# Second layer's q and k weights centred per head on chip, and VectorE's head multiplications moved

### What does this kernel compute?

```python
def _ln(z, scale=None):
    m = jnp.mean(z, axis=-1, keepdims=True)
    v = jnp.mean(jnp.square(z - m), axis=-1, keepdims=True)
    y = (z - m) * jax.lax.rsqrt(v + EPS)
    return y if scale is None else y * scale
# second layer
qkv = xn @ w_qkv + b_qkv
qkv = qkv.reshape(B, N, 3, NH, HD).transpose(2, 0, 3, 1, 4)
q, k, v = (qkv[0], qkv[1], qkv[2])
q = _ln(q, g_q)          # per head, over HD = 18
k = _ln(k, g_k)
attn = jax.nn.softmax(jnp.einsum('bhqd,bhkd->bhqk', q, k) * HD ** (-0.5), axis=-1)
...
```

### Which lines change?

For the second layer, VectorE subtracts from the q and k columns of the raw weights (and of the bias) the mean of each head's 18 columns, once, before the weights are split. q and k then leave the product already centred: `head_norm` goes, and ScalarE copies q and k from PSUM instead (`keep_qk`). GpSimd multiplies the scale of q's heads by the gains (`rg`), so VectorE multiplies twice per tile and not three times. These multiplications stand behind `low_y` in both slots, and no longer between or behind the two `low_p`.

```diff
+                centred = l == 1 and name == "qkv"
+                if centred:
+                    sp.wait_ge(S["cbias_cent"], 5)
+                sp.dma_start(rawA[96:97, 2, lo:hi], cbias[:, :] if centred else io[Bi[name][l]].rearrange("(a n) -> a n", a=1))\
                     .then_inc(S["raw_qkv_in"], 16)
 
-                sp.dma_start(rawA[97:98, 2, lo:hi], biasL[:, BIAS[name][0]:BIAS[name][1]])\
+                sp.dma_start(rawA[97:98, 2, lo:hi], cbiasL[:, :] if centred else biasL[:, BIAS[name][0]:BIAS[name][1]])\
...
+                sp.dma_start(cbias[:, :], io[Bi["qkv"][1]].rearrange("(p n) -> p n", n=HD)).then_inc(S["g_in"], 16)
...
-        pool.wait_ge(S["g_in"], 32)
+        pool.wait_ge(S["g_in"], 48)
...
-            pool.tensor_tensor(rq[p][:, :], s2[p][:, :], half[:, 0:2 * H], ALU.pow).then_inc(S["qk_rstd"], 1)
+            previous(pool, S["qk_g"], t)
+            pool.tensor_tensor(rq[:, :], s2[p][:, :], half[:, 0:2 * H], ALU.pow).then_inc(S["qk_rstd"], 1)
+            pool.wait_ge(S["qk_rstd"], at(t + 1))
+            pool.tensor_tensor(rg[:, :, :], rq[:, 0:H].unsqueeze(2).to_broadcast([P, H, HD]),
+                               gg[:, :].unsqueeze(1).to_broadcast([P, H, HD]), ALU.mult).then_inc(S["qk_rg"], 1)
...
             previous(act, S["v_mm"], TILES * l)
+            if l:
+                act.wait_ge(S["wqkv_cent"], 3)
...
+                act.wait_ge(S["cbias_cent"], 3)
+                cast(cbiasH[:, :], cbias[:, :], S["cbias_cent"])
...
+        def keep_qk(t, p):
+
+            act.wait_ge(S["qk_mm"], at(t + 1))
+            previous(act, S["qk_g"], t - 1 - TILES)
+            cast(qks2[p][:, :, :, :], bF[:, 0:2, 0:D].rearrange("p a (h d) -> p a h d", h=H), S["qk_cent"])
...
+            if entry == 1:
+                keep_qk(t + 2, 0)
...
             turned_o(t)
             if entry is not None:
+                keep_qk(t + 2, 0)
                 split_v(t + 2, 0)
...
             turned_o(t + 1)
             if entry is not None:
+                keep_qk(t + 3, 1)
                 split_v(t + 3, 1)
...
+        def centre_weights():
+
+            dve.wait_ge(S["raw_qkv_in"], 16 * 14 * 2)
+            groups = [rawA[0:n, k, 0:2 * D].rearrange("p (g d) -> p g d", d=HD) for n, k in ((P, 0), (P, 1), (96, 2))]
+            means = [wmean[0:n, k, :] for n, k in ((P, 0), (P, 1), (96, 2))]
+            for w, m in zip(groups, means):
+                i = dve.tensor_reduce(m, w, AX.X, ALU.add)
+            i.then_inc(S["wqkv_cent"], 1)
+            dve.wait_ge(S["wqkv_cent"], 1)
+            for m in means:
+                i = dve.tensor_scalar(m, m, 1.0 / HD, None, ALU.mult)
+            i.then_inc(S["wqkv_cent"], 1)
+            dve.wait_ge(S["wqkv_cent"], 2)
+            for w, m in zip(groups, means):
+                i = dve.tensor_tensor(w, w, m.unsqueeze(2).to_broadcast([m.shape[0], 2 * H, HD]), ALU.subtract)
+            i.then_inc(S["wqkv_cent"], 1)
+
+        def centre_bias():
+
+            dve.wait_ge(S["g_in"], 48)
+            dve.tensor_reduce(cmean[:, :], cbias[0:2 * H, :], AX.X, ALU.add).then_inc(S["cbias_cent"], 1)
+            dve.wait_ge(S["cbias_cent"], 1)
+            dve.tensor_scalar(cmean[:, :], cmean[:, :], 1.0 / HD, None, ALU.mult).then_inc(S["cbias_cent"], 1)
+            dve.wait_ge(S["cbias_cent"], 2)
+            dve.tensor_scalar(cbias[0:2 * H, :], cbias[0:2 * H, :], cmean[:, 0:1], None, ALU.subtract).then_inc(S["cbias_cent"], 1)
+            dve.wait_ge(S["cbias_cent"], 4)
+            dve.tensor_tensor(cbiasL[:, :], cbias[:, :], cbiasH[:, :].bitcast(F32), ALU.subtract).then_inc(S["cbias_cent"], 1)
+
         def weights_qkv(l):
+            if l:
+                centre_weights()
...
-        def head_norm(t, p):
-
-            u = t - TILES
-            z = bF[:, 0:2, 0:D].rearrange("p a (h d) -> p a h d", h=H)
-            heads = lambda a: a[:, :].rearrange("p (a h) -> p a h", a=2).unsqueeze(3).to_broadcast([P, 2, H, HD])
-            dve.wait_ge(S["qk_mm"], at(t + 1))
-            dve.tensor_reduce(s1[:, :].rearrange("p (a h) -> p a h", a=2), z, AX.X, ALU.add).then_inc(S["qk_sum"], 1)
-            dve.wait_ge(S["qk_sum"], at(u + 1))
-            dve.tensor_scalar(mu[:, :], s1[:, :], 1.0 / HD, None, ALU.mult).then_inc(S["qk_mean"], 1)
-            dve.wait_ge(S["qk_mean"], at(u + 1))
-            for a in range(2):
-                i = dve.tensor_tensor(qks2[p][:, a, :, :], z[:, a, :, :], heads(mu)[:, a, :, :], ALU.subtract)
-            i.then_inc(S["qk_cent"], 1)
...
         def head_norm_end(t, p):
             u = t - TILES
-            heads = lambda a: a[:, :].rearrange("p (a h) -> p a h", a=2).unsqueeze(3).to_broadcast([P, 2, H, HD])
-            dve.wait_ge(S["qk_rstd"], at(u + 1))
-            dve.tensor_tensor(qks2[p][:, 0, :, :], qks2[p][:, 0, :, :], heads(rq[p])[:, 0, :, :], ALU.mult)\
-                .then_inc(S["qk_unit"], 1)
+            dve.wait_ge(S["qk_rg"], at(u + 1))
             dve.wait_ge(S["k_turned"], at(t))
-            dve.tensor_tensor(qks[:, 1, :, 0:HD], qks2[p][:, 1, :, :], heads(rq[p])[:, 1, :, :], ALU.mult)
-            dve.wait_ge(S["qk_unit"], at(u + 1))
-            dve.tensor_tensor(qks[:, 0, :, 0:HD], qks2[p][:, 0, :, :], gg[:, :].unsqueeze(1).to_broadcast([P, H, HD]), ALU.mult)\
-                .then_inc(S["qk_g"], 1)
...
             norm_two(s, back, 0)
             aside(s, 1)
             split_v(t + 2, 0)
-            if entry == 1:
-                head_norm(t + 2, 0)
             low_y2(s, 0)
             low_v(t + 2, 0)
             if entry == 1:
...
             if entry is not None:
                 moments_one(s, entry, 2)
             low_p(t, 1)
-            head_norm_end(t + 1, 1)
             if entry is not None:
                 norm_one(s, entry, 2)
             normalise(t)
             if entry is not None:
                 low_y(t + 2)
+            head_norm_end(t + 1, 1)
             low_o(t)
-            if entry is not None:
-                head_norm(t + 2, 0)
             add_attention(s, back, 0)
             aside(s, 6)
             if entry is not None:
...
             if entry is not None:
                 moments_one(s, entry, 3)
             low_p(t + 1, 0)
+            low_p(t + 1, 1)
+            if entry is not None:
+                norm_one(s, entry, 3)
+            normalise(t + 1)
+            if entry is not None:
+                low_y(t + 3)
             if layout[1] is not None:
                 head_norm_end(t + 2, 0)
-            low_p(t + 1, 1)
-            if entry is not None:
-                norm_one(s, entry, 3)
-            normalise(t + 1)
-            if entry is not None:
-                low_y(t + 3)
             low_o(t + 1)
             if entry is not None:
-                head_norm(t + 3, 1)
                 split_v(t + 3, 1)
             add_attention(s, back, 1)
             if layout[1] is not None:
...
                 weights_w1(0)
             elif place == 1:
                 weights_w2(0)
+                centre_bias()
                 low_bias(1)
             else:
                 for m in range(3 * (place - 2), 3 * (place - 1)):
```

More of the change, by code:

```diff
@@ L136, in program @@
     gg = sb("gg", [P, HD])
+    cbias = sb("cbias", [3 * H, HD])
+    cbiasH = sb("cbiasH", [3 * H, HD], F32R)
+    cbiasL = sb("cbiasL", [3 * H, HD])
+    cmean = sb("cmean", [2 * H, 1])
+    rg = sb("rg", [P, H, HD])
     ys = [sb(f"ys{j}", [P, 3 * P]) for j in range(2)]
@@ L171, in program @@
     adab = shared[0:1, :]
+    wmean = shared[:, 0:6 * H].rearrange("p (k g) -> p k g", k=3)
     mask = sb("mask", [96, 2])
     *qks2, sq = (shared[:, 2 * a * D:2 * (a + 1) * D].rearrange("p (a h d) -> p a h d", a=2, h=H) for a in range(3))
-    s1 = sb("s1", [P, 2 * H])
     s2 = [sb(f"s2{j}", [P, 2 * H]) for j in range(2)]
-    mu = sb("mu", [P, 2 * H])
-    rq = [sb(f"rq{j}", [P, 2 * H]) for j in range(2)]
+    rq = sb("rq", [P, 2 * H])
     bF, bB, bM = (ctx.enter_context(nc.psum_tensor(f"bank{c}", [P, n, 512], F32)) for c, n in zip("FBM", (3, 3, 2)))
@@ L197, in program @@
         stats aggr scaled normed spread yTl v_r v_l maxed0 maxed1 shifted0 shifted1 pT_l0 pT_l1 recip onormed ospread oT_l
-        gated resid stats2 aggr2 scaled2 normed2 spread2 y2T_l gated2 resid2 qk_sum qk_mean qk_cent qk_var qk_unit
-        eps1 rstd1 eps2 rstd2 v_m qk_eps qk_rstd qk_g g_made stored
+        gated resid stats2 aggr2 scaled2 normed2 spread2 y2T_l gated2 resid2 qk_cent qk_var
+        eps1 rstd1 eps2 rstd2 v_m qk_eps qk_rstd qk_rg qk_g g_made stored
+        cbias_cent wqkv_cent
     """.split()}
@@ L278, in load_qkv_out @@
                     sp.dma_start(dst, src).then_inc(S["raw_qkv_in"], 16)
-                sp.dma_start(rawA[96:97, 2, lo:hi], io[Bi[name][l]].rearrange("(a n) -> a n", a=1))\
+                centred = l == 1 and name == "qkv"
+                if centred:
+                    sp.wait_ge(S["cbias_cent"], 5)
```

(28 more changed lines are left out.)

### What does the profiler show before the change?

The page is one execution under the profiler, slowest core; times in us unless marked ns, Lnnn a source line. Parts: engine busy times, 40 slices in busy tenths (PEclk is TensorE's granted clock), DMA queues, the critical chain, the costliest instruction groups (busy, mean ns, idle before and its releaser), DMA issues.

```text
span 801.2 us, 21956 instructions
## 1 busy us (share of the span) xinstructions
PE 685.6 (86%) x8507; PEld 596.3 (74%) x8507; DVE 570.6 (71%) x1340; ACT 351.6 (44%) x666; POOL 340.8 (43%) x492
## 2 busy tenths in 40 slices
PE   3984498999999999988678697989899898989787
PEld 1563366898999999888667695878788686878677
DVE  3547545787877878787578678788888888878540
ACT  1333324556556464665144254443525344453421
POOL 4000001534434342615457156484646575573504
PEclk9988659999999999998798786999989898989879
DMA  8060404000000000000020000000000000000000
GB/s 211 11 229 2 101 1 149 2 3 2 0 0 1 0 0 0 0 0 2 1 84 2 1 2 2 16 2 2 15 0 15 0 15 0 15 0 13 3 4 28
DMA packets 11191, 18.68 MB, mean 23 GB/s; under 512 B 2010, under 2 KB 9150, under 8 KB 11140
## 3 DMA queue, kind: packets, MB, share of 16 engines
q1 hardware_dynamic: 11140, 17.98, 7.6%
HBM read 15.59 MB, written 2.36 MB: 22 GB/s over the span
## 4 chain that ended last, share of the span: by engine, by line
PE 43%; DVE 15%; issue 8%; ACT 5%; POOL 5%; DVEq 0%; POOLq 0%; ACTq 0%
PE bankM L928 11%; PE bankF L765 9%; PE bankM L913 6%; PE bankB L856 3%; PE bankB L765 2%; PE bankB L771 2%; PE bankB L876 2%; DVE prob L1334 2%; PE bankF L790 2%; DVE mx L1328 2%; DVE ys L1240 2%; PE bankB L848 1%; DVE os L1374 1%; PE bankM L923 1%; POOL rq L379 1%
## 5 line engine op out<-in xcount | busy, mean ns | idle before, releaser
L913 PE MATMUL bankM<-y2T,W 128*128 128x256 f32 x1008 | 154.3, 297 | 8.4 <-ACT gl L585 7.6
L913 PEld LDWEIGHTS bankM<-y2T,W 128*128 128x128 f32 x1008 | 132.8, 195 | 12.1 <-ACT gl L585 10.0
L370 POOL TENSOR_SCALAR ve<-mv 128x1 f32<-128x1 f32 x64 | 18.1, 283 | 229.5 <-DVE mv L1228 227.7
L395 POOL TENSOR_TENSOR hl<-gl,hh 128x256 fp32r<-128x256 f32 x144 | 108.5, 753 | 12.0
L765 PE MATMUL bankF<-Wqkv,yT 128*128 128x288 f32 x672 | 104.2, 309 | 7.9 <-DVE yT L1264 7.6
L765 PEld LDWEIGHTS bankF<-Wqkv,yT 128*128 128x128 f32 x672 | 97.3, 199 | 11.0 <-issue 10.8
L928 PE MATMUL bankM<-W2h,hh 128*128 128x288 f32 x288 | 103.9, 361 | 0.0
L928 PE MATMUL bankM<-W2l,hh 128*128 128x288 f32 x288 | 90.7, 315 | 0.0
L928 PE MATMUL bankM<-W2h,hl 128*128 128x288 f32 x288 | 90.2, 313 | 0.0
L379 POOL TENSOR_TENSOR rq<-s,half 128x32 f32<-128x32 f32 x16 | 89.1, 5566 | 1.3
L393 POOL TENSOR_SCALAR hh<-gl 128x256 fp32r<-128x256 f32 x144 | 60.8, 422 | 60.2 <-issue 47.7
(11 more groups left out here) (126 smaller groups left out, 1426.3 us busy)
## 6 DMA issues: line engine op xcount, KB each, us to landing
rawC<-in_L_cond_w_dram SPq DMA_DIRECT2D x2, 1296.0 KB
X<-in_x_dram SPq DMA_DIRECT2D x4, 576.0 KB, 8.4
rawA<-in_L_cond_w_dram SPq DMA_DIRECT2D x4, 576.0 KB
out_dram<-X SPq DMA_DIRECT2D x16, 144.0 KB, 1.7
X<-in_L_cond_ada_w_dram SPq DMA_DIRECT2D x2, 648.0 KB
rawA<-in_L_cond_w_mod_dram SPq DMA_DIRECT2D x2, 648.0 KB
rawA<-in_L_cond_qkv_w_dram SPq DMA_DIRECT2D x2, 432.0 KB
rawA<-in_L_cond_w_dram SPq DMA_DIRECT2D x6, 144.0 KB
```

Of the source, the lines that this page charges most:

```text
L370: pool.tensor_scalar(ve[n][:, :], mv[n][:, 1:2], EPS, None, ALU.add).then_inc(eps_sem, 1)
L395: pool.tensor_tensor(hl[:, c, :], gl[:, c % 3, :], hh[:, c, :].bitcast(F32), ALU.subtract)\
L913: i = pe.matmul(bM[:, c % 2, 0:2 * P], W1[:, a, c * P:(c + 1) * P], y2T[:, b, :], start=(n == 0), stop=(n == len(PASSES) - 1))
```

### How fast was the old version?

| What | us |
|---|---|
| median of 3 runs | 807.29 (802.9 to 807.87) |
| the profiled execution | 802.98 |
| its span in the profile | 801.2 |
| TensorE matmuls busy | 685.6 (86%) |
| VectorE busy | 570.6 (71%) |
| ScalarE busy | 351.6 (44%) |
| GpSimd busy | 340.8 (43%) |

### What did the forecast say?

The prediction took the second layer's steady steps to be bound by a chain mostly beside the change, with VectorE waiting for TensorE's projection. Its terms, +6.7 + 0.8 - 2 - 1.4 = +4 us, gave 811 us, between 803 and 817.

### Did it help?

The kernel now needs 1.1% more time.

The changed kernel took 811.79 us (median of 14 runs, 808.08 to 816.25), the kernel before 801.38 us (median of 14 runs, the 3 known ahead among them). The ratio is 1.0109, with an interval from 1.0087 to 1.013: about 8.7 us slower (0.0109 x 801.38). The two medians alone differ by 10.4 us, which is the interval's upper end; this text goes by the ratio.

A forecast was written before the change was run, and what follows sets the result against it.

The forecast's parts named there:

- The size of the centring: At the second layer's weight split: nine VectorE instructions of about 4.9 us, casts laid bare, VectorE and TensorE resuming 6.7 us later.
- the steady steps: Second layer's steady stage: removed VectorE work mostly becomes waiting for TensorE's attention projection; gain 0.3 us per step, 2 us over seven.
- The softmax chain as the way to the other side: Rival: 2.2 us less VectorE work per tile shortens this chain 1 us a tile over fourteen, about 797 us; faster chance 0.10.
- The wait for GpSimd's power where the second layer begins: VectorE's 5.89 us wait moves behind y's low parts; next norm's scale still queues behind the power, so only 1.4 us return.
- The start: At the kernel's start: the bias centring and one more load add about 0.8 us.
- The sum: Whole kernel: +6.7 weight centring, +0.8 start, -2 steady steps, -1.4 wait for the power, together +4 us.

### Why was the prediction right, and where it was off?

**The main cause.** The kernel became about 8.7 us slower (811.79 against 801.38 us, ratio 1.0109) because the one-time centring of the q and k weights was put in front of the weight split, where ScalarE, VectorE and TensorE all stand behind it. Without those nine instructions the kernel took 802.36 us (ratio 1.0013); with the same instructions moved to VectorE's waits in the second step it took 803.56 us (ratio 1.0026). So 7.7 of the 8.7 us are the centring (0.0109 - 0.0013, times 802 us), and 6.7 us (0.0109 - 0.0026) are its place and not its work; by the intervals each of the two is good to about 3 us.

**The size of the centring: right.** The prediction put 4.9 us for the nine instructions and 6.7 us for the delay, since the casts lose the VectorE work that hid them. In the trace the instructions run from 358.86 to 363.43 us (4.6 us), VectorE then waits 2.70 us for the casts instead of 0.56 us, and the step with the split grew from 54.82 to 61.61 us, by 6.8 us. TensorE resumes as much later: its products with the low parts of P start at 370.02 us against 360.05 us, and 3.35 us of that were there ahead of the centring (356.19 against 352.84 us at the step's first gate product).

**Nothing gained in the steady steps: right in kind, and the 2 us granted all the same were too much.** The prediction said that VectorE's reduction and subtractions fill a wait for the attention projection, so that taking them away leaves VectorE waiting. The row it read this from could not decide it: VectorE's next instruction started at 572.97 us, within 0.1 us both of the projection's end (572.93) and of the end of VectorE's own subtractions (573.03). The runs decide it. Five second-layer steps took 228.29 us before and 228.39 us after. With neither centring in, the new steps alone gave 802.9 us (ratio 1.0003). With the removed reduction and subtractions put back as dead work (same shapes, on a constant tile, the result unused) the changed kernel took 809.34 us (ratio 1.0121), no slower than without it. VectorE's waits for v's high part and for the projection grew from 12.5 to 49.2 us, by more than the 26.1 us that its busy time lost. The prediction's 0.3 us per step, from an earlier norm, are not seen: 0.1 us over five steps, the other way.

**The softmax chain as the way to the other side: did not happen.** The prediction's rival had the saved VectorE time shorten that chain by 1 us a tile, for 797 us. The run with neither centring (ratio 1.0003, 0.998 to 1.0027) and the one with the dead work rule it out.

**The wait for GpSimd's power where the second layer begins: mechanism right, gain smaller than put.** The prediction gave 1.4 us back there, since the multiplications would no longer wait, while the next norm's scale still stands behind the power. It does: the norm's second half waits 7.36 us for it. The turning of y did come 1.5 us earlier, counted from the start of the power (8.06 us behind it, 400.10 - 392.04, against 9.58 us, 391.87 - 382.29). The 14 q and k products behind it started 11.41 us after the power's start (403.45 - 392.04), before 12.25 us (394.54 - 382.29). But they took 3.34 us, where the kernel before took 2.10 us, at a mean granted clock of 0.59 against 1.00, and so ended 14.75 us behind the start of the power, against 14.35 us. The traces of all five other kernels with the new order show the same earlier start, 11.26 to 11.42 us, and products of 2.11 us (clock 1.00, without the weight centring) to 2.92 us (clock 0.69, with the centring in the second step), which end at 13.37 to 14.33 us. So the products start 0.8 to 1.0 us earlier, and the clock that they then get, one execution each, leaves between all of that and nothing.

**The start: not shown.** 0.8 us were put for the bias centring and the extra load. In the trace the four VectorE instructions and the cast take 0.98 us on the way to the split of v; without them the kernel took 813.66 us (ratio 1.0146, 1.0111 to 1.0181), so no gain can be seen, and whether there is a cost under 1 us stays open. The first stage, which holds all of it, took 167.42 us without the weight centring and 167.41 us with the dead work (bias centring in both), and 167.87 us without the bias centring.

**The sum.** Of the costs, 7.5 us together, the 6.7 us of the weight centring were right (6.8 us in the trace), and the 0.8 us at the start are shown by no run. The returns of 3.4 us taken off them (2 us from the steady steps, 1.4 us where the second layer begins) are the step that failed: with neither centring in, the kernel took 802.9 us, -1.6 to +2.2 us against the kernel before by its interval. That the forecast of 811 us still meets the median of 811.79 us is luck, two errors against each other: 4 us were added to 807.29 us, the median of three runs, and 14 runs put the kernel before at 801.38 us (two further series of it at 803.4 and 802.55 us). The measured difference is about twice the one forecast. About 1 us of it (8.7 - 7.7) is not assigned; the intervals of the runs are wider than that.

### What carries over to other kernels?

One-time work is paid by where it stands: in front of a split that two more engines wait for, 4.6 us of VectorE cost 6.8 us; the same instructions in the waits of an earlier step cost nothing that can be told from noise (a ratio of 1.0026, 0.9997 to 1.0055, against 1.0013, 0.998 to 1.0045, without them). Before granting a gain to work taken off an engine, look at what its next instruction starts on: here it started within 0.1 us of another engine's end, and the work taken away became a wait. Where the engine's own work ends at the same moment, as here, put the work back as dead work and see whether the time moves. When a wait is moved along a queue, look for what else stands in the same queue behind the slow instruction.

### What did the runs show of the hardware that was not expected?

TensorE's clock makes differences between single executions that look like effects of the change. The second batch of modulation products, near the start, is the plainest. The view is busy time by stretch (us, TensorE products, weight loads, VectorE, ScalarE and GpSimd with their instructions, then granted clock, DMA share, GB/s); first before, then after, then the kernel without any centring:

```profile
122.00:130.00 8.00, 6.48 (x30) 3.77 (x29) 3.92 (x9) 2.92 (x7) 0.00 (x0) 1.00 0.23 75
```

```profile
123.00:134.00 11.00, 10.51 (x32) 5.82 (x31) 4.06 (x9) 2.93 (x7) 0.00 (x0) 0.65 0.18 61
```

```profile
123.00:133.00 10.00, 9.47 (x37) 5.55 (x35) 5.51 (x13) 4.09 (x9) 0.94 (x2) 0.86 0.19 63
```

The changed kernel ran this stretch at 0.65, the kernel with the whole change and the removed reduction and subtractions put back as dead work at 1.00 (2.4 GHz, in 123 to 131 us), and the kernel with no centring at 0.86. In the changed kernel's execution the batch began at 1.00, and the clock fell to 0.50 inside it (0.50 from 127 us on) while TensorE did not stop; the batch took 9.46 us (121.51 to 130.97), before 7.30 us (119.82 to 127.12). So the 171.06 us of the first stage in the profile of after (before: 167.08 us) hold 3.7 us that the dead-work kernel, with the same work in this stage, does not show (167.41 us).

The last stage is such a case too: 109.20 us in after, 105.07 us before, 104.80 us with the dead work. One of its steps (701.99 to 748.97 us in after) took 46.98 us, before 44.67 us. The same view for 25 to 35 us behind the step's start, after and then before:

```profile
727.00:737.00 10.00, 10.00 (x113) 8.66 (x114) 5.00 (x16) 2.53 (x5) 2.99 (x6) 0.50 0.00 0
```

```profile
717.86:727.86 10.00, 9.78 (x130) 8.39 (x130) 7.33 (x19) 2.53 (x5) 2.59 (x5) 0.82 0.00 0
```

The kernel without the weight centring, which is no slower than the kernel before, has such a step too, at another place (47.00 us from 600.87 us, clock 0.50 in 625.87 to 635.87 us). It is not the change.

The Trainium skill, in "TensorE: Matmul & The Clock Gate", Part 1, says that the throttled state is the default and that activity releases it; the low clock (0.56 in 400 to 407 us of after) behind TensorE's wait of 6.85 us for the norm agrees. The first batch of these products does not: in 104 to 115 us TensorE's busy column is full for 11.00 of 11 us (the last 1.6 us are attention products) and the granted clock stays at 0.50, the lower level (1.2 GHz), in after as, from 103 to 114 us, in all seven profiled kernels:

```profile
104.00:115.00 11.00, 11.00 (x78) 5.42 (x80) 2.58 (x6) 2.55 (x6) 0.00 (x0) 0.50 0.00 0
```

The measurement decides here: a full busy column (the ends of products in it are modelled) is no sign of the higher clock.
